# Expert weights loaded and split during the last attention turn of a decoder layer

**Profile.** How to read it: one execution, slowest core, us unless ns; L and a number is a source line. 1 busy time by engine, 2 the same in 40 slices (tenths; PEclk the granted TensorE clock), 3 DMA queues, 4 the chain that set the end, 5 groups by cost and what they waited for, 6 DMA issues and landing times. The chain is left out here.

```text
span 1293.8 us, 28852 instructions
## 1 busy us (share of the span) xinstructions
PE 1123.1 (87%) x8704; PEld 934.9 (72%) x8705; DVE 743.4 (57%) x2100; ACT 533.9 (41%) x1368; POOL 393.7 (30%) x357
## 2 busy tenths in 40 slices
PE   4578898998989989899899898987279999999995
PEld 3467787787878778787788787875147777777774
DVE  6445766667666675676656766665834434434431
ACT  2224534435354353443544535435424444344442
POOL 1322243142331423324223243141113333333332
PEclk8689998998999999899899999997669999999998
DMA  4110101101011011010110101004423333333332
GB/s 160 58 29 2 38 26 45 36 16 36 31 39 36 25 37 45 16 36 25 45 36 16 36 25 45 29 18 156 179 51 58 61 58 60 59 57 57 61 59 28
DMA packets 46574, 62.46 MB, mean 48 GB/s; under 512 B 8624, under 2 KB 39104, under 8 KB 46416
## 3 DMA queue, kind: packets, MB, share of 16 engines
q1 hardware_dynamic: 31952, 44.05, 10.7%
q0 software_dynamic: 14592, 18.02, 8.4%
HBM read 38.52 MB, written 23.48 MB: 48 GB/s over the span
## 5 line engine op out<-in xcount | busy, mean ns | idle before, releaser
L1778 POOL DMA_INDIRECT out<-yo,yi x72 | 111.6, 1549 | 231.5 <-DMA out<-yo,yi 175.6
L1510 ACT ACTIVATE pr<-psum,nmx 128x256 f32<-128x256 f32 x256 | 118.9, 488 | 64.5 <-DVE nmx L1083 64.5
L535 PE MATMUL psum<-w,xT 128*128 x432 | 122.0, 419 | 0.8 <-DVE xT L1386 0.8
L1716 POOL TENSOR_TENSOR ctx_l<-ctx_raw,ctx_h 128x1024 fp32r<-128x1024 f32 x16 | 38.2, 2386 | 269.9 <-ACT ctx_h L1496 269.9
L535 PE MATMUL psum<-w,hT 128*128 x864 | 119.8, 288 | 0.0
L1391 DVE TENSOR_TENSOR hT<-psum,hT 128x512 fp32r<-128x512 f32 x72 | 49.8, 691 | 105.1 <-ACT hT L1651 105.1
L535 PEld LDWEIGHTS psum<-w,hT 128*128 128x128 f32 x864 | 106.9, 189 | 0.1
L1083 DVE TENSOR_REDUCE nmx<-psum 128x2 f32<-128x512 f32 x128 | 79.3, 682 | 46.7 <-PE psum L535 46.6
L1651 ACT ACTIVATE hT<-psum 128x512 fp32r<-128x512 f32 x72 | 43.2, 600 | 121.7 <-PE psum L900 121.7
L718 PE MATMUL psum<-ident,pr 128*128 128x128 f32 x512 | 86.9, 340 | 3.1 <-ACT pr L1510 3.1
L535 PEld LDWEIGHTS psum<-w,xT 128*128 128x128 f32 x432 | 78.2, 195 | 14.6 <-issue 1.2
(11 more groups left out here) (212 smaller groups left out, 2644.4 us busy)
## 6 DMA issues: line engine op xcount, KB each, us to landing
xt<-slot_in SPq DMA_DIRECT2D x72, 130.0 KB, 2.0
ctx_raw<-in_ctxT SPq DMA_DIRECT2D x16, 512.0 KB, 3.3
w<-in_ew SPq DMA_DIRECT2D x16, 512.0 KB, 6.8
xa<-in_x SPq DMA_DIRECT2D x16, 256.0 KB, 3.6
out<-xc SPq DMA_DIRECT2D x16, 256.0 KB, 2.2
mrow<-in_maskrow SPq DMA_DIRECT2D x16, 128.0 KB, 3.6
slot_in<-pad SPq DMA_DIRECT2D x9, 130.0 KB, 2.2
out<-yo,yi POOLq DMA_INDIRECT x72, 3.7
```

Source lines behind the costliest of these rows:

```text
L535: return nc.tensor.matmul(o, l, r, start=first, stop=last)
L1510: ins = A.activation(pr[:, h, :], xbank(n)[:, g * T:(g + 1) * T], ACT.Exp, bias=nmx[:, t, h:h + 1], accum_out=rsum[:, t, h:h + 1])
L1716: G.tensor_tensor(ctx_l[:].rearrange("p c s -> p (c s)"), ctx_raw[:].rearrange("p c s -> p (c s)"), ctx_h[:].rearrange("p c s -> p (c s)") ...
L1778: G.indirect_dma_start(out[:, :], bass.IndirectOffsetOnAxis(ap=yi[:, k:k + 1], axis=0), yo[:, k, :], None, compute_op=ALU.add).then_inc(ad ...
```

**Starting point.**

- profiled execution, its own time: 1295.61 us
- its span: 1293.8 us
- PE busy: 1123.1 us (87%)
- DVE busy: 743.4 us (57%)
- ACT busy: 533.9 us (41%)
- POOL busy: 393.7 us (30%)

**Task.**

```python
x = x + retention(layernorm(x))
x = x + xattn(ctx_2048, layernorm(x), mask)
t = layernorm(x).reshape(4096, 256)
logits = silu(t @ rw1 + rb1) @ rw2 + rb2
vals, idx = top_k(logits, 2)
w = softmax(masked to the two chosen)
eh = silu(einsum('td,edh->teh', t, ew1) + eb1)
eo = einsum('teh,ehd->ted', eh, ew2) + eb2
x = x + t + einsum('te,ted->td', w, eo)
```

**Modification.** The buffers of the first part are declared in another order, so that those that the last turn has finished with lie under the weights that are loaded first: five experts instead of four are loaded after the retention of the last sequence, the others at three later points of the last cross-attention turn. The high parts of experts 0 and 1 are copied within that turn, those of 2 to 7 behind it. The low parts of experts 0, 1, 6 and 7 go to GpSimd, those of 2 to 5 stay with VectorE, expert 2 within the turn. The bias is put in place by GpSimd before the last scatter instead of after the meeting, GpSimd no longer drains for the meeting, VectorE drains after the table. The padding writes are split between the queues of SP and ScalarE, two of them go to the start. The table has fewer steps that wait for the step before.

```diff
-EARLY = 4
+EARLY = 5
...
+            sp.wait_ge(ld["const"], CONSTS * 16)
+            sp.dma_start(out[B * T:B * T + P, :], pad[:, 0:D]).then_inc(padded, 16)
+            sp.dma_start(slot_in[E * CAP:ROWS, :], pad[:]).then_inc(padded, 16)
             with sp.Fori(1, B - 1) as b:
...
             context(B - 1)
-            store_x2(B - 2)
...
             for e in range(EARLY):
                 weights(e)
-            sp.wait_ge(*x_read(B - 1, X_O))
-            for e in range(EARLY, E):
-                weights(e)
+            store_x2(B - 2)
+            sp.wait_ge(xa_used, B)
+            sp.wait_ge(*x_read(B - 1, X_Y))
+            weights(5)
+            sp.wait_ge(x_filled, x_item(B - 1, X_V1))
+            weights(6)
+            sp.wait_ge(x_filled, x_item(B - 1, X_S[1][3]))
+            weights(7)
             store_x2(B - 1)
-            sp.wait_ge(ld["const"], CONSTS * 16)
-            sp.dma_start(out[B * T:B * T + P, :], pad[:, 0:D]).then_inc(x2_out, 16)
 
             sp.wait_ge(pads_s, 1)
-            for e in range(E):
+            for e in range(0, E, 2):
                 at = sp.value_load(run_i[0:1, e:e + 1], min_val=e * CAP, max_val=e * CAP + B * T)
                 sp.dma_start(slot_in[bass.ds(at, P), :], pad[:]).then_inc(padded, 16)
-            sp.dma_start(slot_in[E * CAP:ROWS, :], pad[:]).then_inc(padded, 16)
-            sp.wait_ge(tab_s, 4)
-            sp.wait_ge(padded, 16 * (E + 1))
+            sp.wait_ge(tab_s, 3)
+            sp.wait_ge(padded, 16 * (E + 2))
             sp.wait_ge(scattered, 16 * TOPK * NT)
-            sp.wait_ge(phase1, 4)
+            sp.wait_ge(phase1, 3)
...
 # TensorE
-            pe.wait_ge(tab_s, 4)
+            pe.wait_ge(tab_s, 1)
...
 # VectorE, in turn
+                if x and not r: low_weights(2)
                 if r: r_y(i)
                 if x: x_x2(j)
                 if x: x_norm3(j)
...
             turn(B, False, True, True)
-            for e in range(4):
+            for e in range(3, 5):
                 low_weights(e)
             z_sum(B - 1)
             z_r1(B - 1)
-            for e in range(4, 6):
-                low_weights(e)
+            low_weights(5)
             z_route(B - 1)
             z_pick(B - 1)
             z_slots(B - 1)
-            dve.drain().then_inc(phase1, 1)
+            dve.wait_ge(*z_read(B - 1, Z_RK))
+            V.tensor_copy(run_i[:], run[:]).then_inc(pads_s, 1)
...
-            for e in range(6, E):
-                low_weights(e)
-            dve.wait_ge(phase1, 4)
+            dve.drain().then_inc(phase1, 1)
+            dve.wait_ge(phase1, 3)
...
 # ScalarE, in turn
                 if x: x_v(j, 1)
+                if x and not r: high_weights(0)
...
                 if x: x_probs(j, 1, 2)
+                if x and not r: high_weights(1)
                 if x: x_u(j)
...
-            for e in range(4):
+            for e in range(2, 7):
                 high_weights(e)
             z_t3(B - 1)
-            high_weights(4)
+            high_weights(7)
             z_r1(B - 1)
-            high_weights(5)
             z_route(B - 1)
-            for e in range(6, E):
-                high_weights(e)
             act.drain().then_inc(phase1, 1)
+            act.wait_ge(pads_s, 1)
+            for e in range(1, E, 2):
+                at = act.value_load(run_i[0:1, e:e + 1], min_val=e * CAP, max_val=e * CAP + B * T)
+                act.dma_start(slot_in[bass.ds(at, P), :], pad[:]).then_inc(padded, 16)
...
 # GpSimd, in turn
+                if x and not r: low_weights(0)
                 if z: scatter(i - 2)
+                if x and not r: low_weights(1)
...
             turn(B, False, True, True)
+            pool.wait_ge(x_filled, x_item(B - 1, X_O))
+            pool.wait_ge(b_parts_s, 2)
+            for part in range(2):
+                pool.dma_start(bias[part:part + 1, 0:E * H], b_parts[:, part, 0:E * H // P]).then_inc(bias_in, 16)
+                pool.dma_start(bias[part:part + 1, E * H:], b_parts[:, part, E * H // P:]).then_inc(bias_in, 16)
+            for e in range(6, E):
+                low_weights(e)
             turn(B + 1, False, False, True)
-            pool.drain().then_inc(phase1, 1)
...
-            pool.wait_ge(phase1, 4)
...
+            pool.wait_ge(phase1, 3)
+            pool.wait_ge(tab_s, 4)
             pool.sem_inc(freed, 4)
-            pool.wait_ge(x2_out, 16 * (B + 1))
+            pool.wait_ge(x2_out, 16 * B)
+            pool.wait_ge(padded, 16 * (E + 2))
```

More of the change, by code:

```diff
@@ L98, in build @@
         ones_e = sb("ones_e", [P, E])
+        iota_p = sb("iota_p", [P, FT])
         t_e = sb("t_e", [P, FT])
@@ L132, in build @@
         rot_b = sq[:].rearrange("p g t -> p (g t)").rearrange("p (t f) -> p t f", t=TPB)
[L134 to L148, removed]
         xnT = s1("xnT", [P, 2, KD, T], f32r)
@@ L151, in build @@
         kT = s1("kT", [P, 2, KD, T], f32r)
-        t2T = s1("t2T", [P, 2, KD, T], f32r)
+        gate = s1("gate", [P, KV, T])
+        w_p = s1("w_p", [P, KV, D])
+        xn = s1("xn", [P, TPB, D])
+        xa = s1("xa", [P, TPB, D])
+        xr = s1("xr", [P, TPB, D])
+        sel8 = s1("sel8", [2 * NH, KV, P], f32r)
+        w_s = s1("w_s", [P, 2, KC, 2 * D], f32r)
         ctx_h = s1("ctx_h", [P, KC, T], f32r)
@@ L156, in build @@
         ctx_l = s1("ctx_l", [P, KC, T], f32r)
+        w_t = s1("w_t", [P, 2, KD, D], f32r)
+        q2T = s1("q2T", [P, 2, KD, T], f32r)
+        w_o = s1("w_o", [P, 2, 2 * KD, D], f32r)
+        pr = s1("pr", [P, NH, T])
+        k2T = s1("k2T", [P, 2, KD, T], f32r)
+        t2T = s1("t2T", [P, 2, KD, T], f32r)
+        uT = s1("uT", [P, 2, KD, T], f32r)
+        b_k = s1("b_k", [P, KD])
+        b_q = s1("b_q", [P, KD])
+        sel64 = s1("sel64", [P, KV, NH])
+        selh = s1("selh", [2 * NH, KD, P], f32r)
+        xb = s1("xb", [P, TPB, D])
+        xn2 = s1("xn2", [P, TPB, D])
         ctx_sb = (ctx_h, ctx_l)
@@ L159, in build @@
         neg = s1("neg", [P, T], bf16)
-        k2T = s1("k2T", [P, 2, KD, T], f32r)
-        q2T = s1("q2T", [P, 2, KD, T], f32r)
         k2f = rot_a[:, 0, :].rearrange("p (g t) -> p g t", g=KD)
@@ L165, in build @@
         riT = s1("riT", [2 * NH, T], f32r)
-        pr = s1("pr", [P, NH, T])
-        uT = s1("uT", [P, 2, KD, T], f32r)
         u_raw = q2f
@@ L1192, in z_slots, with low_weights @@
                 V.tensor_copy(posu[:], posf[:]).then_inc(pos_s, 1)
+            def low_weights(e):
+                dve.wait_ge(hi_w, 2 * (e + 1))
+                for n in range(2):
+                    V.tensor_tensor(w12[:, e, n, 1, :], w12[:, e, n, 1, :].bitcast(f32),
+                                    w12[:, e, n, 0, :].bitcast(f32), ALU.subtract).then_inc(lo_w, 1)
             def turn(i, r, x, z):
@@ L1232, in turn @@
                 if x: x_norm3(j)
[L1234 to L1239, removed]
             dve.sem_inc(r_by_dve, r_all["dve"])
@@ L1291, in _ @@
             V.tensor_copy(run[:], base[:])
+            V.memset(ones_e[:], 1.0)
+            V.tensor_scalar(iota_p[:], iota_t[:], float(P), None, ALU.mult)
             V.tensor_copy(before[:], before_f).then_inc(setup2, 1)
@@ L1333, in _, with after @@
             z_slots(B - 1)
-            dve.drain().then_inc(phase1, 1)
+            dve.wait_ge(*z_read(B - 1, Z_RK))
+            V.tensor_copy(run_i[:], run[:]).then_inc(pads_s, 1)
             steps = [0]
-            def after(ins):
-                steps[0] += 1
+            def after(ins, count=1):
+                steps[0] += count
                 ins.then_inc(n_s, 1)
@@ L1346, in _ @@
                 dve.sem_inc(count, 2)
-            dve.wait_ge(*z_read(B - 1, Z_RK))
-            V.tensor_copy(run_i[:], run[:]).then_inc(pads_s, 1)
-            V.memset(ones_e[:], 1.0)
             after(V.tensor_tensor(n_sl[:], run[:], base[:], ALU.subtract))
@@ L1356, in _ @@
                                   cum[:].unsqueeze(1).to_broadcast([P, FT, E]), ALU.is_ge))
[L1357 to L1366, removed]
+            V.tensor_tensor(past_t[:], past[:], n_t[:].unsqueeze(1).to_broadcast([P, FT, E]), ALU.mult).then_inc(n_s, 1)
+            after(V.tensor_reduce(t_e[:], past[:], AX.X, ALU.add), 2)
+            V.tensor_reduce(t_s[:], past_t[:], AX.X, ALU.add).then_inc(n_s, 1)
+            V.scalar_tensor_tensor(t_row[:], t_e[:], float(CAP), iota_p[:], ALU.mult, ALU.add).then_inc(n_s, 1)
+            after(V.tensor_scalar(t_ok[:], t_e[:], float(E), None, ALU.is_lt), 3)
             V.tensor_tensor(tab[:, 0, :], t_e[:], t_ok[:], ALU.mult).then_inc(tab_s, 1)
             V.tensor_tensor(tab_f[:], t_e[:], t_ok[:], ALU.mult).then_inc(tab_s, 1)
+            V.tensor_scalar(t_pad[:], t_ok[:], -float(E * CAP), float(E * CAP), ALU.mult, ALU.add).then_inc(n_s, 1)
+            after(V.scalar_tensor_tensor(t_row[:], t_s[:], -float(P), t_row[:], ALU.mult, ALU.add), 2)
+            after(V.tensor_tensor(t_row[:], t_row[:], t_ok[:], ALU.mult))
```

(14 more changed lines are left out.)

**Effect.** Run time stayed within half a per cent, up by 0.37%.

The kernel got slower: 1300.22 us (median of 20 runs) against 1295.57 us (median of 20), ratio 1.0037 with a 95% interval of 1.0022 to 1.0053. Single executions of either kernel scatter by some 10 us (1294.21 to 1304.49 after, 1289.95 to 1300.50 before). The profiled execution after took 1302.16 us, its span is 1300.1 us; it lies 2 us above its kernel's median, that of before lies on its own.

A forecast was written before the change was run, and what follows sets the result against it. TensorE's idle 17.96 us before the expert stage bounds the change: routing about 5 us earlier, 4.62 us of subtractions off the path and 0.9 from the table start TensorE 10 us earlier, giving 1286.0 us, range 1283.5 to 1289.5.

The forecast's parts named there:

- these go to GpSimd, off the path: Behind the table: 4.62 us of subtractions for experts 6 and 7 leave VectorE for GpSimd, free near 923.
- Routing 5 us earlier: Last sequence's routing: VectorE subtracts for three experts ahead of it, not six, ending near 921.5, about 5 us earlier.
- The shorter end: table in fewer steps, paddings on two queues, no drain of GpSimd, bias early: Before the expert stage: reordered table saves about 0.9 us; paddings start near 926.6, land in time; GpSimd's drain gone.
- VectorE's drain near 932.5 releases the tile's load, and TensorE starts near 936.5: Start of expert stage: after the drain, 0.9 us for the register, 2 to 3 for the tile; TensorE 10 us earlier.
- The expert tiles shift as a block: Expert stage: 72 tiles, same instructions, limited by TensorE; the span shortens by exactly what the first transpose moves forward.
- The copies inside the last turn fall into waits: Last attention turn: the weight splits placed inside it fall into waits of ScalarE and VectorE; no size given.
- The way to lose: GpSimd and VectorE slow each other: at twice the durations table ends near 945, about 1299 us; chance of slower 0.03.

**Why the prediction was wrong.**

The prediction was 1286.0 us, 10 us faster; the kernel became 4.65 us slower (1300.22 against 1295.57, interval of the ratio 1.0022 to 1.0053).

The main cause is that GpSimd's subtractions and VectorE's operations on two SBUF tensors did not run at the same time: whichever came second waited at least until the other's whole instruction was done. With GpSimd's four experts left out, and all else of the change in place, the kernel took 1285.0 us, 15 us less than the changed kernel; with the same subtractions done by VectorE it took 1289.85 us. The first of these lies 1 us from the prediction, but it leaves out work that the prediction counted as done for nothing, so it shows that GpSimd's work was not free, and not that the forecast could be had.

The step that failed is "these go to GpSimd, off the path". The prediction took GpSimd's free time for free: four subtractions of 2.39 us from 913 on, done near 923, and VectorE's three experts at 1.15 us per subtraction as if alone. In the changed kernel's trace the last four subtractions of GpSimd began at 921.58, because the last turn began 3 us later and was held up itself, and took 14.3 us, until 935.84. Five operations of VectorE waited in the last turn and behind it: 1.8 us for the difference of the two best logits of the sequence before (1.97 instead of 0.14), 2.8 us for the low part of the attention output (3.53 instead of 0.69), 2.2 us for the router's product (2.88 instead of 0.69), and 2.1 us for each of expert 5's subtractions (3.36 and 3.35 instead of 1.22). That is 11.1 us, most of the 12.8 us that the way to the expert stage is shorter without GpSimd's subtractions (83.16 to 70.37 us from the output product of the last retention, which opens the last turn, to the first transpose of the expert stage).

Point by point:

- *Routing 5 us earlier.* Right in itself, and lost to the collisions. From the last cross-attention sum to the logits it was 18.80 us before, 20.74 in the changed kernel, 13.41 without GpSimd's subtractions.
- *The shorter end: table in fewer steps, paddings on two queues, no drain of GpSimd, bias early.* Right. From the logits to the first transpose it was 20.47 us before and 15.57 after. This part of the gain is in the measured time; which of the four gave how much was not tried apart. From the logits to the table's last step it was 10.7 us instead of 11.9, 1.2 us saved where 0.9 had been estimated.
- *VectorE's drain near 932.5 releases the tile's load, and TensorE starts near 936.5.* The time was right by luck. With GpSimd's subtractions left out the table was done at 931.56, earlier than predicted, but the load waited for the last scatter, which landed at 933.31, and went out at 934.17; TensorE started at 936.53. The landing of the scatter is what now ends the passage, and the prediction did not have it in its sum.
- *The expert tiles shift as a block.* Not to the microsecond. From the first transpose to the end it was 346.95 us before and 347.68 after, but 349.04 with all subtractions on VectorE and 343.51 with GpSimd's in quarters, with the same instructions of TensorE. In the second 10 us of this stretch the granted clock was 0.83, 0.79, 0.61 and 1.00 in this order.
- *The copies inside the last turn fall into waits.* Right for ScalarE: without GpSimd's work the turn took 41.24 us, before 41.62. Wrong for GpSimd: in the changed kernel it took 46.85 us, 5.2 more than before. 2.8 of them are the wait of the attention output's low part, and 1.3 came ahead of it, behind the wait of the logits' difference. About 1 us more went to the output product (6.5 us to its sum instead of 5.5): TensorE had stood idle for 5.2 us before it instead of 2.4, and the mean granted clock in it was 0.55 instead of 0.69, that is, more of it passed at the lower of the two levels (0.50, 1.2 GHz), at which the expert stage starts in both kernels.
- *The way to lose.* It was named: the two engines slowing each other, 1299 us, thought of as twice the durations. Slower was given 3 chances in 100. A row that spoke for it was there: of GpSimd's two additions of 128x512 in each turn (`rot_a`) the second took 1.65 us instead of 1.30 in 14 of the 16 turns of the kernel before. In the turn shown here it began while VectorE's router product, with two SBUF inputs, ran, and ended 1.1 us behind it; the first ran beside an operation of VectorE that takes one input from PSUM, and took its 1.29 us:

```profile
613.11 0.68 DVE L1139 SCALAR_TENSOR_TENSOR r<-r1th,r 128x512 f32<-128x512 f32 x1
613.27 1.65 POOL L1700 TENSOR_TENSOR rot_a<-rot_a,sq 128x512 f32<-128x512 f32 x1 [0.85 <-DVE sq L1003]
```

The rule stands in the Trainium skill, page "SBUF — State Buffer", section "Who interferes with whom": a VectorE instruction with two SBUF inputs contends with a GpSimd instruction that reads SBUF, and the one that starts second is blocked, not throttled, for the whole of the other. The traces agree on who blocks whom. Operations with two SBUF inputs were stretched by up to 2.8 us; the one beside the same GpSimd work whose second input came from PSUM kept its 0.69 us; and with GpSimd's subtractions cut into quarters of 0.72 us the same operations took 0.99 and 1.15 us instead of 3.53 and 2.88. In one point the traces go further: the wait was not always over after one instruction. GpSimd's first subtraction behind the last turn, 5.93 us instead of 2.33, waited through the rest of one VectorE subtraction, two whole ones and a sum, and the 2.8 us wait of the attention output's low part is longer than one subtraction of GpSimd. What decides which engine goes next is not shown.

What stays open: the passage in the two traces is only 2.3 us longer (83.16 against 80.89 us), and the medians differ by 4.65 with an interval of about 2.9 to 6.9. The new places of the buffers alone gave a ratio of 1.0016 (1.0000 to 1.0031), so they may hold the rest or nothing. The last turn began at 869.26 us in the changed kernel's trace and at 865.96 before, 3.3 us that lie ahead of the passage. Steady turns last the same in both traces (530.7 us for ten); if there is a loss it lies in the first turns, where five traces with the new places differ by 3.2 us among themselves.

**What to carry to other kernels.**

GpSimd is no spare VectorE: before work is moved to it, look at what VectorE does in the same stretch, and count the two engines' operations on pairs of SBUF tensors one after the other, as they ran here. Here 2.33 us on GpSimd did the work of 1.15 to 1.22 us on VectorE and held VectorE up by as much as 2.8 us at a time; giving the work back to VectorE, in its own waits and behind its part of the routing and the table, won 10 us against the changed kernel and 6 against the kernel before. If GpSimd has to take part, let it work beside operations that read PSUM, or in small pieces, so that a waiting operation on the path loses a piece and not a whole instruction; with quarters the kernel was as fast as before (1294.83 us), not faster.

**What the runs showed of the hardware.**

- The wait appears in the trace as busy time of the engine that waits: the router's product stands as 2.88 us of VectorE, GpSimd's first subtraction as 5.93, with no idle time before the extra part and no releaser. The lists of waits don't have it at all. It is found by comparing the longest with the median duration of one shape (for GpSimd's eight subtractions the shortest, the median and the longest are 2331, 2357 and 5930 ns).
- A short operation waits as a long one does: a difference of 128x2 elements, 0.14 us alone, took 1.97 us.
- With GpSimd's subtractions cut into quarters, operations of VectorE on a single SBUF tensor were stretched too: the four comparisons of 128x8 against a value per row took 2.62 us instead of 0.63, and adding a constant to 128x2 elements took 0.75 us instead of 0.16. Maxima over PSUM were not: four of 128x512 beside GpSimd's whole subtractions took 2.49 us, as without them.
- Cutting GpSimd's subtraction into four cost it a fourth more: 4 x 0.72 us instead of 2.33.
